# Projection and attention as one program, with the last block's products among the first row scores

**Trace summary.** One profiled execution on the slowest core, in us unless ns is written; L12 is line 12 of the kernel. 1 busy time (PEld: TensorE's weight loads), 2 busy tenths in 40 slices (PEclk: granted clock), 3 DMA queues, 4 the chain that ended last, 5 costly groups with the idle time before them and its releaser, 6 DMA issues. The chain is left out here.

```text
span 2220.5 us, 31870 instructions
## 1 busy us (share of the span) xinstructions
PE 1965.5 (89%) x11664; PEld 1113.2 (50%) x11664; DVE 1426.0 (64%) x2444; ACT 1142.3 (51%) x2391; POOL 216.9 (10%) x251
## 2 busy tenths in 40 slices
PE   6994999999999999659999997768999999997685
PEld 5772333333333333348888885554444444443464
DVE  5314899999999995364434233536777787752677
ACT  3220788788888888213322221213777777772143
POOL 0000010000000000240011010000100000002413
PEclk9995999999999999679999999885999999996898
DMA  6447245335335431153010000454334444410511
GB/s 220 163 147 130 35 62 72 69 63 81 71 60 82 74 55 48 39 186 107 4 38 20 20 20 19 165 127 94 59 78 80 83 89 89 83 54 26 183 47 67
DMA packets 133436, 178.18 MB, mean 80 GB/s; under 512 B 48244, under 2 KB 59380, under 8 KB 133136
## 3 DMA queue, kind: packets, MB, share of 16 engines
q1 hardware_dynamic: 132168, 173.97, 33.9%
q10 hardware_dynamic: 728, 1.41, 0.5%
q0 software_dynamic: 384, 0.77, 0.2%
HBM read 111.21 MB, written 64.36 MB: 79 GB/s over the span
## 5 line engine op out<-in xcount | busy, mean ns | idle before, releaser
L826 DVE TENSOR_REDUCE maxesB<-s_psB 128x1 f32<-128x1024 f32 x512 | 601.2, 1216 | 92.3 <-PE s_psB L866 92.3
L788 ACT ACTIVATE probsB<-st_psB 128x512 f32<-128x512 f32 x1024 | 528.8, 603 | 129.3 <-PE st_psB L877 129.2
L823 DVE CUSTOM_DVE_ANT_0 junkG<-s_psG,ramp 128x896 bf16<-128x896 f32 (+7 forms) x512 | 368.1, 756 | 127.7 <-PE s_psG L866 116.3
L877 PE MATMUL st_psB<-q_stackB,k_stackB 50*128 50x512 f32 x1024 | 407.9, 474 | 9.5 <-DMA q_stackB<-mpartsB 4.9
L788 ACT ACTIVATE probsG<-st_psG 128x512 f32<-128x512 f32 (+3 forms) x768 | 326.2, 492 | 123.8 <-PE st_psG L888 66.0
L866 PE MATMUL s_psB<-k_stackB,q_stackB 48*128 48x512 f32 x1024 | 354.1, 454 | 27.5 <-DMA k_stackB<-k_parts 20.6
L877 PEld LDWEIGHTS st_psB<-q_stackB,k_stackB 50*128 50x128 f32 x1024 | 168.7, 186 | 276.6 <-ACT probsB L788 240.1
L877 PE MATMUL st_psG<-q_stackG,k_stackG 54*128 54x512 f32 (+3 forms) x768 | 270.7, 430 | 20.9 <-ACT probsG L788 15.1
L866 PE MATMUL s_psG<-k_stackG,q_stackG 52*128 52x512 f32 (+3 forms) x768 | 261.8, 432 | 30.3 <-DMA q_stackG<-bias_copy 17.9
L910 PE MATMUL o_psB<-probsB,v_onesB 128*32 128x512 f32 x2048 | 276.9, 613 | 0.0
L866 PEld LDWEIGHTS s_psB<-k_stackB,q_stackB 48*128 48x128 f32 x1024 | 158.4, 191 | 116.4 <-DVE maxesB L826 86.2
(11 more groups left out here) (229 smaller groups left out, 2774.9 us busy)
## 6 DMA issues: line engine op xcount, KB each, us to landing
q_stackB<-q_parts SPq DMA_DIRECT2D x93, 128.0 KB
k_stackB<-k_parts SPq DMA_DIRECT2D x93, 128.0 KB
q_stackG<-q_parts SPq DMA_DIRECT2D x93, 128.0 KB
q_parts<-partsA SPq DMA_DIRECT2D x16, 512.0 KB, 2.8
k_parts<-partsA SPq DMA_DIRECT2D x16, 512.0 KB, 2.8
turns<-o_copyB SPq DMA_DIRECT2D x32, 256.0 KB, 2.6
q_parts<-partsF SPq DMA_DIRECT2D x16, 512.0 KB, 2.8
turns<-o_copyG SPq DMA_DIRECT2D x32, 256.0 KB, 3.4
```

Of the source, the lines that this page charges most:

```text
L788: act.activation(probs[:, (i % ring) * GH + h, first:HALF], st_ps[:, n % n_st, first:HALF], ACT.Exp).then_inc(st_used, 1)
L823: dve.tensor_tensor_reduce(junk[:, n % JUNK, 0:width], scores, ramp[:, SEQ - width:SEQ], 1.0, LOWEST, ALU.add, ALU.max, out).then_inc(maxe ...
L826: dve.reduce_max(out, scores, AX.X).then_inc(maxed, 1)
L877: ins = pe.matmul(st_ps[:, n % n_st, first:HALF], kst[at, it % 3, h % kh, kt * P:(kt + 1) * P], qst[at, it % 3, half, h % GS, first:HALF], ...
```

**Timings so far.**

| what | value |
|---|---|
| median of three runs | 2228.81 us (2210.6 to 2229.83) |
| the profiled execution: its own time, its span | 2222.25 us, 2220.5 us |
| TensorE busy, granted clock over the span | 1965.5 us (89%), 0.926 |
| VectorE, ScalarE, GpSimd busy | 1426.0, 1142.3, 216.9 us |
| layer 0: last product of the projection begins, first step begins, first exp begins | 165.9, 220.9, 221.8 us |
| layer 0: SyncE issues the second set of stacks from, the output stage's two x loads until | 186.8, 208.4 us |
| layer 0: SyncE issues the transfer of the first maxima from | 216.9 us |
| layer 1: last product of the projection begins, first step begins, first exp begins | 1474.7, 1521.8, 1523.6 us |

**Reference program.**

```python
x = x + _layernorm(_L0_attn_ref(_layernorm(x), w_q, w_k, w_v, w_o))
x = x + _layernorm(_L0_ffn_ref(_layernorm(x), ...))
x = x + _layernorm(_L1_attn_ref(_layernorm(x), Wqkv, Wo))
x = x + _layernorm(_L1_ffn_ref(_layernorm(x), ...))

# layer 0: 32 heads, each with its own k and v
q, k, v = (proj(w_q), proj(w_k), proj(w_v))
attn = softmax(einsum('bhqd,bhkd->bhqk', q, k) / sqrt(16))
out = einsum('bhqk,bhkd->bhqd', attn, v) ... @ w_o.T
# layer 1: one k and v for all heads, alibi, causal
scores = where(causal, einsum('bqhd,bkd->bhqk', q, k) * scale + alibi, NEG_INF)
attn = einsum('bhqk,bkd->bqhd', softmax(scores), v) ... @ Wo
```

**Patch.**

`project` and its program are gone; a class `Project` holds the same work, and `attention` calls it inside its own program. All tiles get fixed places in SBUF, so that the stacks lie where the raw weights lay; the PSUM banks are shared. The projection works through three blocks as before. SyncE fetches the first stacks after the second block is stored, ahead of the third block's stores, with all its issues on one queue instead of two. The fourth block's products are dealt out evenly among the units of `before`, in three PSUM banks instead of six. The maxima of halves whose units lie all in `before` are sent in that order too. `ramp` is loaded at the start of layer 1's program instead of layer 0's, and the constants are issued ahead of x.

```diff
+    def bank(self, u, nb):
+        return 2 + u % 6 if nb < NB - 1 else 8 - self.LAST + u % self.LAST
...
+    def sync(self, sp, load_more):
+
+        load_block(sp, self.n, self.x, 0)
+        self.w.load(sp)
+        load_block(sp, self.n, self.x, 1)
+        for nb in range(NB - 1):
+            if nb + 2 < NB:
+                load_block(sp, self.n, self.x, nb + 2, (self.n.normed, TB * (nb + 1)))
+            if nb == NB // BATCH:
+                self.stored_block(sp, nb - 1)
+                load_more()
+            for u in range(self.n_out):
+                self.store(sp, nb, u)
...
+    def plan_ahead():
+
+
+        order, given = [], 0
+        for j, n in enumerate(before):
+            order.append(("unit", n))
+            order += [("turn", t) for t in early_turns if j == min(UNITS * (t + 1) + 1, len(before) - 1)]
+            due = proj.n_out * (j + 1) // len(before)
+            order += [("out", u) for u in range(given, due)]
+            given = due
+        return order
...
-            load_stacks(sp, 0, range(0, 1))
-            load_v(0)
+            def load_more():
+                sp.wait_ge(proj.w.ready, proj.w.total)
+                load_stacks(sp, 0)
+                load_v(0)
+
+            for dst, src in constants:
+                sp.dma_start(dst, src).then_inc(const_loaded, 16)
+            proj.sync(sp, load_more)
+            for kind, n in ahead:
+                if kind == "out":
+                    proj.store(sp, NB - 1, n)
+                elif kind == "turn":
+                    max_rows(n)
+                    after_rows(n)
             sp.wait_ge(stacks, n_loads)
             load_stacks(sp, 1)
+            proj.stored_block(sp, NB - 1)
             out.w.load(sp)
             out.load(sp, 0)
             sp.wait_ge(out.x_loaded, 16)
             out.load(sp, 1)
...
-            for n in before:
-                maximum(n)
+            proj.vector(dve)
+            dve.wait_ge(const_loaded, 16 * len(constants))
+            lows = 0
+            for kind, n in ahead:
+                if kind == "unit":
+                    maximum(n)
+                elif kind == "out" and 0 < n <= proj.ns:
+                    proj.low(dve, NB - 1, lows)
+                    lows += 1
...
             pe.wait_ge(fixed, 16 * SIDES)
-            for n in before:
-                for part in range(len(row_parts(*units[n][:2]))):
-                    row_scores(n, part)
-            for t in early_turns:
-                turn_max(t)
+            proj.others_left(pe)
+            holds = {}
+            for kind, n in ahead:
+                if kind == "unit":
+                    for part in range(len(row_parts(*units[n][:2]))):
+                        row_scores(n, part)
+                elif kind == "turn":
+                    bank = 4 + where["max", n, 0] % n_st
+                    if bank in holds:
+                        pe.wait_ge(*proj.taken(holds[bank], NB - 1))
+                    turn_max(n)
+                else:
+                    proj.product(pe, NB - 1, n)
+                    holds[proj.bank(n, NB - 1)] = n
+            proj.last_left(pe)
```

More of the change, by code:

```diff
@@ L174, with __init__ @@
 class Weights:
-    def __init__(self, sb, sems, tag, aps):
+    def __init__(self, sb, sems, tag, aps, raws=None):
         self.raw, self.high, self.low, self.order = {}, {}, {}, list(aps)
@@ L213, in split_piece, with total @@
                            ALU.subtract).then_inc(self.ready, 1)
+    @property
+    def total(self):
+        return self.count(self.order[-1])
     def count(self, k):
@@ L290, in block_residual_add @@
         pool.tensor_tensor(x, x, r.tile(nb, i), ALU.add).then_inc(r.added, 1)
[L293 to L442, removed]
-                        for t in range(TB):
-                            ins = pe.transpose(bank[:, t * vwide:(t + 1) * vwide], vt[vrows, t * P:(t + 1) * P],
-                                               ident[vrows, vrows])
-                    elif u in splits:
-                        for c in range(DC):
-                            ins = split_product(pe, bank, w.parts(o[1], c, slice(o[2], o[2] + P)), n.parts(nb, c),
-                                                c == 0, c == DC - 1)
-                    else:
-                        t = vs.index(u)
-                        for c in range(DC):
-                            ins = split_product(pe, bank, n.parts(nb, c, slice(t * P, (t + 1) * P)),
-                                                w.parts(o[1], c, slice(o[2], o[2] + o[3])), c == 0, c == DC - 1)
-                    ins.then_inc(made, 1)
[L457 to L464, removed]
-                products(nb, range(4, n_out), nb == 0)
@@ L468, in attention, with __init__, stores, stored_block @@
-def attention(nc, sb, ps, sems, tag, causal, qparts, kparts, vrows, out, turns, inverses, ident, ramp, halves, masks, fixed_k, bias_q):
+class Project:
+    LAST = 3
+    def __init__(self, weights, early, late, sems, tag, banks, raws, x, ident, w_aps, outputs):
+        self.x, self.ident, self.outputs, self.banks = x, ident, outputs, banks
+        self.n_out = len(outputs)
+        self.splits = [u for u, o in enumerate(outputs) if o[0] == "split"]
+        self.vs = [u for u, o in enumerate(outputs) if o[0] == "v"]
+        self.ns, self.nv = len(self.splits), len(self.vs)
+        assert self.splits == list(range(self.ns)) and self.vs and self.n_out % 3 == 0
+        self.n = Norm(early, lambda *_: banks[:, 0:2, :].rearrange("p b (c q) -> p b c q", c=DC), sems, tag)
+        self.parts = late(f"parts{tag}", [P, self.ns, 2, BLK], F32R)
+        first_v = outputs[self.vs[0]]
+        self.turned_v = first_v[4]
+        self.vrows = slice(first_v[2], P)
+        self.vwide = first_v[3] if self.turned_v else D
+        self.vout = late(f"vout{tag}", [P, TB, self.vwide // 2 if self.turned_v else D], F32)
+        self.vt = late(f"vt{tag}", [P, BLK], F32) if self.turned_v else None
+        self.w = Weights(weights, sems, tag, w_aps, raws)
+        self.made, self.vt_out = sems("product_made"), sems("v_rows_ready")
+        self.hi_out, self.low_out, self.v_out = sems("part0_ready"), sems("parts_ready"), sems("v_ready")
+        self.stored = [sems(f"stored{i}") for i in range(3)]
+    def stores(self, u, nb):
+        return self.stored[u % 3], 16 * (nb * (self.n_out // 3) + u // 3 + 1)
+    def stored_block(self, engine, nb):
+        for u in range(self.n_out - 3, self.n_out):
+            engine.wait_ge(*self.stores(u, nb))
+    def bank(self, u, nb):
+        return 2 + u % 6 if nb < NB - 1 else 8 - self.LAST + u % self.LAST
+    def taken(self, u, nb):
+        if u in self.splits:
+            return self.low_out, nb * self.ns + self.splits.index(u) + 1
+        return self.v_out, nb * self.nv + self.vs.index(u) + 1
+    def bank_free(self, u, nb):
+        ring = 6 if nb < NB - 1 else self.LAST
+        if u >= ring:
+            return self.taken(u - ring, nb)
+        return self.taken(self.n_out + u - ring, nb - 1) if nb else None
+    def others_left(self, pe):
+        pe.wait_ge(self.n.ready, TB * NB)
+        for u in range(self.n_out - 6, self.n_out - self.LAST):
+            pe.wait_ge(*self.taken(u, NB - 2))
+    def last_left(self, pe):
+        for u in range(self.n_out - self.LAST, self.n_out):
+            pe.wait_ge(*self.taken(u, NB - 1))
+    def store(self, sp, nb, u):
+        o = self.outputs[u]
+        sp.wait_ge(*self.taken(u, nb))
+        if u in self.splits:
+            s = self.splits.index(u)
+            src = self.parts[o[3]:o[3] + o[4], s, :, :].bitcast(F32)
+        else:
+            s = self.vs.index(u)
+            src = self.vout[:, :, :] if o[4] else self.vout[:, s, :].rearrange("p (g c) -> p g c", g=NG)
+        if nb or u >= 3:
+            sp.wait_ge(*(self.stores(u - 3, nb) if u >= 3 else self.stores(self.n_out + u - 3, nb - 1)))
+        sp.dma_start(o[-1](nb, s), src).then_inc(self.stored[u % 3], 16)
+    def copy(self, act, nb, u):
+        o, bank = self.outputs[u], self.banks[:, self.bank(u, nb), :]
+        act.wait_ge(self.made, nb * self.n_out + u + 1)
+        if nb:
+            act.wait_ge(*self.stores(u, nb - 1))
+        if self.turned_v and u == 0:
+            if nb:
+                act.wait_ge(self.made, nb * self.n_out)
+            act.activation(self.vt[self.vrows, :], bank[self.vrows, :], ACT.Copy).then_inc(self.vt_out, 1)
+        if u in self.splits:
+            rows = slice(o[3], o[3] + o[4])
+            act.activation(self.parts[rows, self.splits.index(u), 0, :], bank[rows, :], ACT.Copy,
+                           scale=o[5]).then_inc(self.hi_out, 1)
+        elif o[4]:
+            act.activation(self.vout[:, :, :], bank[:, 0:TB * self.vwide].rearrange(
+                "p (t c) -> p t c", t=TB)[:, :, self.vwide // 2:], ACT.Copy).then_inc(self.v_out, 1)
+        else:
+            act.activation(self.vout[:, self.vs.index(u), :], bank[:, :], ACT.Copy).then_inc(self.v_out, 1)
```

(207 more changed lines are left out.)

34 lines of the change are left out of this document (7 added, 27 removed).

**Effect.** Run time went down by 1.6%.

| | kernel before | changed kernel |
|---|---|---|
| median | 2227.64 us (2210.6 to 2229.83, 4 runs) | 2191.67 us (2183.55 to 2195.62, 4 runs) |
| ratio | | 0.9839, 95% interval 0.9801 to 0.9877 |
| profiled execution, span | 2222.25, 2220.5 us | 2191.72, 2189.8 us |
| TensorE busy, granted clock | 1965.5 us, 0.926 | 1945.7 us, 0.938 |

The account below looks back on a forecast made before the run. The prediction took the order of two separate stages, projection then row-score units, to bound the kernel. Its terms 41 - 6 + 31 + 8 = 74 us took 2229 to 2155 us, range 2130 to 2185.

Parts of the forecast that it names:

- Layer 0's joint: Layer 0, last projection block to first step: 88.4 us become one mixed stretch of 47 us bound by TensorE; gain about 41.
- Layer 1's joint: Layer 1, from about 1461 to 1521.8 us: block and 32 units mixed take 30 us against 61; gain about 31.
- layer 1's mixed stretch: Layer 1, last block's products among 32 units: VectorE bounds, 22.9 + 3.6 us and some waiting make 30 us.
- some waiting: Layer 1's mixed stretch: waiting added to VectorE's 22.9 + 3.6 us of work to make 30; 3.5 us.
- The 6 us taken back: Layer 0: SyncE's loads now begin at the first step and the second half's maxima wait behind them; 6 us lost.
- The 8 us for a full clock: Layer 1, 1535 to 1550 us: the clock, 0.50 before, should be full without the pause; 8 us gained.

**Why the prediction was wrong.**

**Layer 0's joint, forecast at 41 us, was right.** The last block's products and the 23 units (a unit is the row scores of 128 queries of one head and their maxima) were to share one stretch, bound by TensorE at 47 us with 32 of VectorE. It took 43.4 us at full clock, with VectorE busy for 31.9, and the first exp begins at 180.9 us instead of 221.8: 40.9 gained. That the figure agrees so closely is luck in part: the stretch was 3.6 us shorter than forecast, and it began 2.6 us later than in the kernel before, which was not forecast.

**Layer 1's joint, forecast at 31 us, gave -0.7 from the load of x to the first exp, and this is the step that failed.** The prediction ended the mixed stretch at the last maximum and began the first step there. It did not ask what that step opens with. In layer 1 all 32 units of the first group of heads lie ahead of the first step, so the step's first row score belongs to the second group and needs that group's stacks (its q and k parts). SyncE issues those after the last product's store, as the program had them after the first group's. Before, 28 us of units hid the transfer; once these units moved under the projection nothing was left to hide it, and TensorE stood idle for 16.8 us, from 1474.5 to 1491.3. **The main cause of the shortfall is this late issue: with the second stacks issued right after the third block's stores, and nothing else changed, the kernel took 2162.5 us instead of 2191.7.** By the ratios to the kernel before, 0.9738 and 0.9839, that is about 22 us, and the waits that went are 23: 16.4 ahead of layer 1's first step and 6.5 in layer 0's steps. The profiles of the two are 32 us apart, 21 in layer 1 ahead of its first exp and 11 in layer 0's steps; the 9 beyond the waits go for the most part with a higher clock (0.93 against 0.80 in layer 1's mixed stretch, 0.91 against 0.77 in the first 40 us or so of layer 0's steps), and no run shows that they are the early issue's doing.

The Trainium skill, DMA: Bandwidth & Descriptors, Anatomy of one DMA — SWDGE (gpsimd) path, says that a DMA engine waits on no semaphore and that every wait is the issuing sequencer's, ahead of the dispatch. By that, a transfer starts no sooner than its place in SyncE's list allows, however early its data are there; the trace agrees: the second group's data come from the first two blocks, stored by 1418.9 us, and the issue is at 1477.5, right behind the maxima and the last product's store.

**The size of layer 1's mixed stretch, forecast at 30 us with VectorE as its bound, was wrong as well.** It took 40.8 us from the first row score to the end of the last maximum, with 26 of VectorE. The sum of VectorE's work was right; the term that was mis-sized is "some waiting", 3.5 us in the forecast: VectorE waited 14.6 us for row scores. VectorE was not the larger sum either: reckoned as for layer 0, TensorE's 16.5 us of products and half of its 23.0 us of row scores make 28 us at the full clock, against 26.5, and the profile has TensorE busy for 33.1 of the 40.8 us. The two engines waited for each other in turn. A product is a run of 12 matmuls, only two wide units (over 512 keys, two PSUM banks each) fit in PSUM ahead of it, and VectorE waited 4.5 us behind each of the last two. The clock had a part: it averaged 0.80 in the stretch, and fell where TensorE waited for VectorE between rows of wide units. In the run with the stacks early the same order of work took 36.0 us at a mean clock of 0.93, and VectorE waited 9.9. So some 5 of the 10.8 us too many went with the clock, and 6 were still there at 0.93; how many of those would go at the full clock or with more banks stays open, as no run held the clock or gave the units more banks. Dealing the products by the units' widths, on top of the early stacks, took 39.3 us at 0.87 and did not help. With all products ahead of the units the work took 40.4 us at 0.71, so that in these executions mixing won between nothing and some 4 us.

**The 6 us taken back for the second half's maxima in layer 0 came as 8.6, by two waits and a fallen clock.** TensorE waited 3.0 us for the second stacks and 3.5 for the maxima behind them; its clock was at 0.63 in 9 us of steps ahead of the first wait and at 0.59 in 11 us behind the second. The prediction saw that SyncE's list was late there and did not carry the thought to layer 1. With the early stacks both waits are gone, and in three runs layer 0's steps took 674.4 to 680.9 us, against 676.9 before.

**The 8 us for a full clock in layer 1's first steps did not come.** The clock was to stay up because there would be no pause. There was one of 16.8 us, and TensorE was granted 0.50 through the 33.7 us behind it. The Trainium skill, TensorE: Matmul & The Clock Gate, HAM oscillation — how this bites in real kernels, describes such a case: TensorE falls to the low clock in the wait for a transfer and begins the next group of matmuls cold. The trace agrees on the 0.50 behind the wait, but the wait is not what brought the clock down: the last product ahead of it, from 1460.9 to 1466.4, ran at the low clock already, its matmuls at 0.63 us each against 0.40 at full. With the wait gone the steps still began at 0.50 (1458 to 1475): the clock had been back at 1.00 from 1443.8 to 1454 and fell again at the end of the mixed stretch, where TensorE waited for VectorE four times, 0.41 to 1.65 us each. These steps gained only 2.4 us. With x also loaded ahead of the constants the clock was full 9 us behind the first step, and the steps took 482.7 us, 8.2 less than before: the size forecast was a fair one, and that the joint would bring it was not.

**A loss that was not forecast: the projection starts later.** The constants are now issued ahead of x and the weights follow x closely; in layer 0 x, issued at 2.6 us, lands at 12.4, where it was issued at 0.75 and landed at 6.1. The first product begins at 24.4 us instead of 20.0. In layer 1 it begins 20.9 us after the issue of x instead of 17.6, which is the rest of what was lost there: with the fourth block reached 3.5 us later, the stretch 10.8 us too long and 18.0 us between its last maximum and the first step, nothing is left of the 31. With the early stacks and x ahead of the constants layer 0's first product began at 20.4, and the kernel took 2150.7 us, 77.7 under the kernel before in the same comparison. That is near the 74 forecast for the change itself, but it took two further edits and is not by the forecast's path: layer 1's joint gives 18.5 us there and not 31.

**What to carry to other kernels.**

When work that stands between two stages is moved under the first, list every transfer that was hidden behind that work, and look at the first instruction of the next stage for what it really waits for; issue those transfers where their data are ready, not where the list had them. Price each joint with its own first consumer, even when two joints share one program: here the same lines gave 40.9 us in one layer and -0.7 in the other. A mix of two engines' work reaches the larger of the two sums only if the engine with that sum is not left without work: in layer 0 that was TensorE, and it was busy for all 43.4 us; in layer 1 the sums are close, TensorE was busy for 33 of 40.8 us and VectorE for 26, and each waited for the other in turn. And put the clock of a stretch beside its length before reading a gain from it: the same mix took 36.0, 38.8 and 40.8 us at clocks of 0.93, 0.82 and 0.80.

**What the runs showed of the hardware.**

TensorE's clock fell within layer 1's mixed stretch although TensorE's waits there were short, none over 0.9 us ahead of 1450: it was 1.00 from 1429 to 1446 us and 0.72 from 1446 to 1470. The fall came in a row of wide units, behind waits of 0.60, 0.18 and 0.18 us for VectorE. With the stacks early it fell at the same place behind the same waits, but was back at the full clock within the next product (matmuls of 0.63 us and then 0.40) and at 1.00 from 1443.8 to 1454, whereas in the changed kernel the last two products ran at the low clock from end to end. Why the one came back and the other did not, no run shows.

x's first megabyte took 9.8 us from issue to use with the constants issued ahead of it and the weights half a microsecond behind it, against 5.4 us with x first and the weights 3.3 us behind. With x first again in the changed program, and the weights 2.7 us behind, it took 5.5 us. Whether the loads ahead of x or those right behind it cost the 4 us is not shown, as the two were changed together.
